# Two graph layers in one kernel: the adjacency matmuls of layer 1 two steps ahead of the attention matmuls, and word transpositions in one group

## The chip, the cores and the metric

One core of a Trainium2 chip runs the whole program. The engines that matter here are TensorE (PE), VectorE (DVE), ScalarE (ACT), GpSimd (POOL) and the queue of SyncE (SP), which issues every DMA. The metric is the device time of one execution in microseconds; of several runs the median counts.

## What is computed

A graph of N = 4096 nodes with D = 256 features and a dense 0/1 adjacency matrix `adj` goes through two layers. The reference, cut to what matters:

```python
# layer 0
a_norm = dinv * (adj + eye) * dinv
x = layernorm(x + relu((a_norm @ x + x) @ W + b))
# layer 1
type_sum = adj @ x                                     # "A": neighbour sums
e = where(adj != 0, exp(-leaky_relu(s_left[:, None] + s_right[None, :], 0.01)), 0)
attn = e / (sum(e, axis=1) + 1e-5)                     # "E": attention
x_a = attn @ (x @ W_sa);  x_b = type_sum @ W_gcnb + b_gcnb
gates = sigmoid(concat(type_sum, x) @ Wa.T + ba), ...
x = layernorm(x + sigmoid(gate_a * x_a + gate_b * x_b))
```

In the kernel both products of layer 1 are taken with x first, and the weights are applied to the 512-column results.

## The kernel before, in words

**Layer 0** goes through 32 row tiles of 128 nodes. Per tile ACT packs the 4096 adjacency values of a row into bytes (L555, four quarters), PE transposes the bytes as words (`turn`, L1092, two halves h = 0 and 1 of four 128x128 transpositions each, into two banks), ACT copies them out (L561), DVE makes floats of them (L769), and PE multiplies them with x (`sum_unit`, L1103, four units of eight matmuls). `turn_pooled` (L1111) and `product` (L1119, L1122) apply W. In `tile` (L1130) the order on PE is turn half 0, units 0 and 1 of the tile before, turn half 1, units 2 and 3, product.

**Layer 1** goes through 8 blocks of 512 target nodes, and in each block through 32 steps k of 128 source nodes. The names used below, for step k of a block:

- f(k): ACT unpacks 128x512 adjacency values to floats (L651). Four slots: f(k) waits until PE has done A(k-4).
- e(k): ACT computes an exponential into the one bank `e1x` (L655). It waits for em(k-1), since that bank is single.
- em(k): DVE forms the masked attention values (L893); POOL adds them up to the row sums (L514, L519).
- hi(k): ACT's rounded copy of em(k) (L664), issued in step k+1 behind e(k+1); lo(k): DVE's remainder (L902), issued behind em(k+1). Four slots each.
- A(k): four matmuls of 512 columns into the banks `accA` (L1193, L1194). They need f(k).
- E(k): six matmuls into the banks `accE`; four need hi(k) (L1204, L1205), the last two lo(k) (L1208).

At the end of a block the accumulators are moved out: ACT writes `otA_hi` (L697, two banks) and `otE_hi` (L703), DVE the remainders `otA_lo` and `otE_lo` (L911). Only then may the first A and E of the next block write those banks. The row sums are turned by four small fp32 matmuls, here called RS (`row_sums`, L1217). The finished block's four tiles are worked off in the steps of the next block: W(t), 24 matmuls of 256 or 258 columns (`weights`, L1232), behind steps 2, 8, 14 and 20, and then on DVE the gates, the weighted sum, the residual and the norm (L938 to L985) at fixed steps up to step 31.

No scheduler is at work: each engine's order is written out by hand, and semaphores hold it. Each engine's `block_steps` runs its 32 steps. Before the change PE issues A(k), E(k) in every step, RS ahead of step 31; ACT issues f(k), e(k), hi(k-1), and all four bank copies ahead of step 3; DVE issues em(k), lo(k-1), and its four remainders ahead of step 3. The sources `xs` come from DRAM in transfers of 1 MB, four steps each, in two slots.

Of the kernel before, what the change touches and what calls it, by code (L numbers as in the profile page):

```python
# [5 lines left out]
ALU = mybir.AluOpType  # L6
# [5 lines left out]
P = 128  # L12
# [8 lines left out]
XS_SLOTS = 2  # L21
# [8 lines left out]
AHEAD = 4  # L30
FIRST_SUMS = 8
# [6 lines left out]
def two_layer_graph_kernel(nc, x, adj, W0, b0, Wsa, asa, Wg, bg, Wa, ba, Wb, bb, out):  # L38
# [7 lines left out]
    ROUND = XS_SLOTS * PACK  # L46
# [8 lines left out]
    with ExitStack() as ctx:  # L55
# [60 lines left out]
        xs, _, at = sb("xs", [P, XS_SLOTS, PACK, 2 * D], F32R, at=a_raw)  # L116
# [177 lines left out]
        def _(sp):  # L294
# [69 lines left out]

            def xs_in(n, s):

                after(sp, s_step, PACK * (n - XS_SLOTS + 1))
                past(sp)
                T, i = group_of(s), s % XS_SLOTS
                sp.dma_start(flat(xs[:, i, :, :]).bitcast(F32), x1_dram[T * PACK * P:(T + 1) * PACK * P, :]  # L370
                             .rearrange("(p b) d -> p (b d)", b=PACK)).then_inc(s_xs[i], 16)
# [174 lines left out]
        def _(act):  # L546
# [98 lines left out]
            def step(n, sl, slot, k):  # L645
# [5 lines left out]
                act.activation(af[:, k % AF_SLOTS, :], chunk, ACT.Copy, bias=-ZERO).then_inc(s_af, 1)  # L651
                after(act, s_em, n)
# [36 lines left out]
            def high_parts(count):  # L689

                after(act, s_q, count * TPB)
                for c in range(KC):
                    if c == 0:
                        act.wait_ge(s_sum, 2 * count + 1)
                    else:
                        act.wait_ge(s_afu, (count + 1) * NT)
                    act.copy(otA_hi[:, c, :], accA[c][:, :]).then_inc(s_oh, 1)  # L697
                for c in range(KC):
# [41 lines left out]
        def _(dve):  # L740
# [164 lines left out]
            def low_parts(count):  # L905

                banks = [*zip(accA, (otA_hi, ) * KC, (otA_lo, ) * KC), *zip(accE, (otE_hi, ) * KC, (otE_lo, ) * KC)]
                for k, (acc_ps, hi, lo) in enumerate(banks):
                    c = k % KC
                    dve.wait_ge(s_oh, 2 * KC * count + 3 + k)  # L910
                    dve.tensor_tensor(lo[:, c, :], acc_ps[:, :], hi[:, c, :].bitcast(F32), ALU.subtract)\  # L911
                        .then_inc(s_ol, 1)

# [152 lines left out]
            low(NB * NT, 0)  # L1066
            sums(NB - 1)
            low_parts(NB - 1)
# [12 lines left out]
        def _(pe):  # L1081
# [48 lines left out]
            def tile(m, i):  # L1130

                for h in range(2):
                    if there(m):
                        turn(m, i, h)
                    for unit in (2 * h, 2 * h + 1):
                        if there(m - 1):
                            sum_unit(m - 1, (i - 1) % 2, unit)
                        if unit == 0 and there(m - 2):
                            turn_pooled(m - 2, i)
# [40 lines left out]
            def step(n, k, landed, start, stop, p):  # L1180

                i = k // PACK % XS_SLOTS
                tile = xs[:, i, k % PACK, :]
                hi = [tile[:, c * P:(c + 1) * P] for c in range(KC)]
                lo = [tile[:, D + c * P:D + (c + 1) * P] for c in range(KC)]
                if k % PACK == 0:
                    pe.wait_ge(s_xs[i], landed)
                pe.wait_ge(s_af, n + 1)
                a, eh, el = af[:, k % AF_SLOTS, :], ehi[:, k % EH_SLOTS, :], elo[:, k % EH_SLOTS, :]
# [105 lines left out]
```

## Time and profile before

| what | us |
|---|---|
| median of 3 runs | 1003.89 (1002.01 to 1004.25) |
| the profiled execution, own time | 1004.53 |
| its span, first to last instruction | 1002.7 |
| PE busy | 950.5 (95%) |
| DVE busy | 864.0 (86%) |
| ACT busy | 691.0 (69%) |
| POOL busy | 499.8 (50%) |
| share of the 16 DMA engines | about 0.9 in layer 0, 0.3 to 0.5 in layer 1 |

Layer 0 fills the span from 0 to 321 us, layer 1 the rest. An engine's busy share is an average over both; what follows reads single block changes and the stretches between them.

### The profile page before, as it was taken

How to read it: one execution, taken by the hardware profiler on the slowest of the kernel's cores; microseconds unless marked ns; L12 is line 12 of the kernel's file. 1: busy time of each engine (PE TensorE's matmuls, PEld its weight loads, DVE VectorE, ACT ScalarE, POOL GpSimd, SP SyncE). 2: the span in 40 equal slices, each digit the busy share in tenths (PEclk: the TensorE clock that was granted, in tenths of full speed). 3: DMA queues.
4: the chain of work that ended last, by engine and by line, in shares of the span. 5: the costliest groups of instructions: out<-in, count | busy, mean ns of one | idle time of the engine just before them, and what ended most of it. 6: DMA issues, size and time to landing. Idle time of an engine off the chain costs nothing. (4 is left out here: it accounts for less than half of the span.)

```text
span 1002.7 us, 18364 instructions
## 1 busy us (share of the span) xinstructions
PE 950.5 (95%) x4490; PEld 782.4 (78%) x4490; DVE 864.0 (86%) x1702; ACT 691.0 (69%) x1266; POOL 499.8 (50%) x547
## 2 busy tenths in 40 slices
PE   4889999999999989999999999999999999999993
PEld 3668888888888768888788788788878878878873
DVE  5488888888888978799799889979979989997986
ACT  6767666666663658776767777777777777777751
POOL 1233233223322657565656656656656665656661
PEclk9999999999999999999999999999999999999997
DMA  9999989888873344543344333333323334232421
GB/s 334 320 346 301 362 259 282 267 278 268 271 220 121 105 147 185 200 137 119 141 166 148 110 117 123 112 137 109 138 99 132 114 111 140 102 141 107 146 67 49
DMA packets 54042, 176.37 MB, mean 176 GB/s; under 512 B 6354, under 2 KB 20466, under 8 KB 45170
## 3 DMA queue, kind: packets, MB, share of 16 engines
q1 hardware_dynamic: 54002, 175.94, 52.2%
q8 instruction: 12, 0.20, 0.1%
q14 instruction: 28, 0.23, 0.1%
HBM read 159.12 MB, written 16.79 MB: 175 GB/s over the span
## 5 line engine op out<-in xcount | busy, mean ns | idle before, releaser
L519 POOL TENSOR_TENSOR acc<-acc,em 128x512 f32<-128x512 f32 x184 | 271.6, 1476 | 182.6 <-DVE w L956 82.4
L1103 PE MATMUL bank<-X,af 128*128 128x512 f32 x1024 | 261.0, 404 | 5.6 <-DVE X L744 4.8
L902 DVE TENSOR_TENSOR elo<-em,ehi 128x512 fp32r<-128x512 f32 x256 | 260.7, 1019 | 0.0
L893 DVE SCALAR_TENSOR_TENSOR em<-bank,qsr,af 128x512 f32<-128x512 f32 x256 | 190.6, 744 | 56.5 <-ACT bank L655 53.6
L1103 PEld LDWEIGHTS bank<-X,af 128*128 128x128 f32 x1024 | 187.9, 191 | 43.4 <-issue 5.6
L655 ACT ACTIVATE bank<-slB,nsr 128x512 f32 (+1 forms) x256 | 175.1, 684 | 53.8 <-DVE em L893 51.6
L651 ACT ACTIVATE af<-adjw 128x512 fp32r (+1 forms) x256 | 161.0, 629 | 65.6 <-PE bank L1194 61.5
L1193 PE MATMUL bank<-af,xs 128*128 128x512 f32 x512 | 202.2, 395 | 2.6 <-DVE otA_lo L911 2.6
L1204 PE MATMUL bank<-ehi,xs 128*128 128x512 f32 x512 | 201.7, 394 | 3.0 <-ACT ehi L664 2.6
L1205 PE MATMUL bank<-ehi,xs 128*128 128x512 f32 x512 | 200.7, 392 | 0.0
L1194 PE MATMUL bank<-af,xs 128*128 128x512 f32 x512 | 200.2, 391 | 0.0
L1208 PE MATMUL bank<-elo,xs 128*128 128x512 f32 x512 | 160.1, 394 | 1.9 <-DVE elo L902 1.8
L664 ACT CAST ehi<-em 128x512 fp32r<-128x512 f32 x256 | 155.1, 606 | 0.5 <-DVE em L893 0.5
L555 ACT ACTIVATE rowb<-raw 128x1024 uint8<-128x1024 f32 x128 | 135.1, 1057 | 14.8 <-DMA raw<-in_adj_dram 14.2
L484 POOL TENSOR_TENSOR vare<-mv,consts 128x1 f32<-128x1 f32 x64 | 24.8, 387 | 198.1 <-DVE mv L811 177.5
L1204 PEld LDWEIGHTS bank<-ehi,xs 128*128 128x128 f32 x512 | 96.5, 188 | 27.9 <-DVE otE_lo L911 3.5
L769 DVE TENSOR_SCALAR af<-adjw 128x1024 fp32r (+1 forms) x128 | 88.1, 693 | 34.2 <-PE bank L1103 16.0
L1193 PEld LDWEIGHTS bank<-af,xs 128*128 128x128 f32 x512 | 96.5, 188 | 24.8 <-DVE otA_lo L911 5.8
L1208 PEld LDWEIGHTS bank<-elo,xs 128*128 128x128 f32 x512 | 95.7, 189 | 25.5 <-DVE elo L902 6.0
L1205 PEld LDWEIGHTS bank<-ehi,xs 128*128 128x128 f32 x512 | 96.6, 189 | 19.9
L1194 PEld LDWEIGHTS bank<-af,xs 128*128 128x128 f32 x512 | 96.6, 189 | 18.6
L514 POOL TENSOR_TENSOR acc_first<-acc_first,em 128x512 f32<-128x512 f32 x48 | 78.1, 1628 | 44.6 <-DVE em L893 42.0
(97 smaller groups left out, 1044.4 us busy)
## 6 DMA issues: line engine op xcount, KB each, us to landing
raw<-in_adj_dram SPq DMA_DIRECT2D x128, 512.0 KB, 5.1
xs<-x_parts SPq DMA_DIRECT2D x64, 1024.0 KB, 4.8
x_parts<-x1p SPq DMA_DIRECT2D x32, 256.0 KB, 5.7
xe<-x_parts SPq DMA_DIRECT2D x32, 256.0 KB, 3.6
X_in<-in_x_dram SPq DMA_DIRECT2D x8, 512.0 KB, 8.7
xres<-in_x_dram SPq DMA_DIRECT2D x32, 128.0 KB, 4.0
adj_spill<-adjw SPq DMA_DIRECT2D x2, 2048.0 KB, 8.5
adjw<-adj_spill SPq DMA_DIRECT2D x2, 2048.0 KB, 9.7
```

The lines of the kernel that those rows point to most:

```text
L519: pool.tensor_tensor(acc[:, :], acc[:, :], em[:, k % EM_SLOTS, :], ALU.add).then_inc(s_rs, 1)
L651: act.activation(af[:, k % AF_SLOTS, :], chunk, ACT.Copy, bias=-ZERO).then_inc(s_af, 1)
L655: act.activation(e1x[:, :], sl, ACT.Exp, bias=nsr[:, T * PACK + b:T * PACK + b + 1], scale=SLOPE - 1.0).then_inc(s_e1, 1)
L664: act.copy(ehi[:, (k - 1) % EH_SLOTS, :], em[:, (k - 1) % EM_SLOTS, :]).then_inc(s_ehi, 1)
L893: dve.scalar_tensor_tensor(out=em[:, k % EM_SLOTS, :], in0=e1x[:, :], scalar=qsr[:, col:col + 1], in1=af[:, k % AF_SLOTS, :].bitcast(F32), ...
L902: dve.tensor_tensor(elo[:, (k - 1) % EH_SLOTS, :], em[:, (k - 1) % EM_SLOTS, :], ehi[:, (k - 1) % EH_SLOTS, :].bitcast(F32), ALU.subtract) ...
L1103: ins = pe.matmul(bank[i][:, :], af0[:, unit, j * P:(j + 1) * P], X[:, unit * JU + j, :], start=(unit == 0 and j == 0), stop=(unit == UNIT ...
L1193: pe.matmul(accA[c][:, :], hi[c], a, start=start, stop=False, skip_group_check=True)
L1194: ins = pe.matmul(accA[c][:, :], lo[c], a, start=False, stop=stop, skip_group_check=True)
L1204: pe.matmul(accE[c][:, :], hi[c], eh, start=start, stop=False, skip_group_check=True)
L1205: pe.matmul(accE[c][:, :], lo[c], eh, start=False, stop=False, skip_group_check=True)
L1208: ins = pe.matmul(accE[c][:, :], hi[c], el, start=False, stop=stop, skip_group_check=True)
```

## The change

In layer 1 the A matmuls run two steps ahead of E. PE's step k issues A(k+2) and then E(k); step 0 first issues A(0) and A(1), and the last two steps hold only E. ACT issues f(k+2) ahead of e(k), and three f in step 0. The bank copies are split: `otA_hi` and `otA_lo` stand ahead of step 1, `otE_hi` and `otE_lo` ahead of step 3 as before. RS moves from the place ahead of step 31 to the place ahead of step 1 of the next block, behind E(0). The sources come in halves, two steps each, in four slots; the memory is the same. In layer 0 both halves of `turn` stand together ahead of the four units. The core of the diff:

```diff
-XS_SLOTS = 2
+XS_SLOTS = 4
+HALF = 2
+LEAD = 2
+AHEAD_A = 1
@@ SP
+            def xs_half(n, h):
+                after(sp, s_step, HALF * (n - XS_SLOTS + 1))
...
+                sp.dma_start(flat(xs[:, i, :, :]).bitcast(F32), x1_dram[...][:, b * 2 * D:(b + HALF) * 2 * D])
             def xs_in(n, s):
-                after(sp, s_step, PACK * (n - XS_SLOTS + 1))
...
+                for a in range(PACK // HALF):
+                    xs_half(n * (PACK // HALF) + a, s * (PACK // HALF) + a)
@@ ACT
             def step(n, sl, slot, k):
+                if k == 0:
+                    for lead in range(LEAD):
+                        floats(n + lead, slot, lead)
+                if k + LEAD < NT:
+                    floats(n + LEAD, slot, k + LEAD)
                 after(act, s_em, n)
...
                 for k in range(NT):
+                    if k == AHEAD_A:
+                        high_A(p)
                     if k == AHEAD - 1:
-                        high_parts(p)
+                        high_E(p)
                     step(n0 + k, flat(slB[:, bass.ds(p, 1), :]), slot, k)
...
+            high_A(NB - 1)
             high(NB * NT, 0)
-            high_parts(NB - 1)
+            high_E(NB - 1)
@@ DVE
+                    if k == AHEAD_A:
+                        low_A(p)
                     if k == AHEAD - 1:
-                        low_parts(p)
+                        low_E(p)
...
             low(NB * NT, 0)
+            low_A(NB - 1)
+            low_E(NB - 1)
             sums(NB - 1)
-            low_parts(NB - 1)
@@ PE, layer 0
-                for h in range(2):
-                    if there(m):
+                if there(m):
+                    for h in range(2):
                         turn(m, i, h)
-                    for unit in (2 * h, 2 * h + 1):
...
+                for unit in range(UNITS):
@@ PE, layer 1
+            def step(n, k, landed, p):
+                if k == 0:
+                    for lead in range(LEAD):
+                        step_A(n + lead, lead, landed(lead), p)
+                if k + LEAD < NT:
+                    step_A(n + LEAD, k + LEAD, landed(k + LEAD), p)
+                step_E(n, k, p)
...
                 for k in range(NT):
-                    if k == NT - 1:
-                        row_sums(p + 1)
-                    step(n0 + k, k, c0 + 16 * (k // ROUND) + 16, k == 0, k == NT - 1, p)
+                    if k == 1:
+                        row_sums(p)
+                    step(n0 + k, k, lambda j: c0 + 16 * (j // ROUND) + 16, p)
...
+            row_sums(NB - 1)
```

ACT at the first block change, before: three steps of f (L651), e (L655), hi (L664), then the four bank copies.

```order
L651 ACTIVATE af<-adjw 128x512
L655 ACTIVATE bank<-slB,nsr 128x512
L664 CAST ehi<-em 128x512
L651 ACTIVATE af<-adjw 128x512
L655 ACTIVATE bank<-slB,nsr 128x512
L664 CAST ehi<-em 128x512
L651 ACTIVATE af<-adjw 128x512
L655 ACTIVATE bank<-slB,nsr 128x512
L664 CAST ehi<-em 128x512
L697 CAST otA_hi<-bank 128x512 x2
L703 CAST otE_hi<-bank 128x512 x2
L651 ACTIVATE af<-adjw 128x512
```

The same place after; f is now L661, e L674, hi L683, the bank copies L716 and L724.

```order
L661 ACTIVATE af<-adjw 128x512 x3
L674 ACTIVATE bank<-slB,nsr 128x512
L683 CAST ehi<-em 128x512
L716 CAST otA_hi<-bank 128x512 x2
L661 ACTIVATE af<-adjw 128x512
L674 ACTIVATE bank<-slB,nsr 128x512
L683 CAST ehi<-em 128x512
L661 ACTIVATE af<-adjw 128x512
L674 ACTIVATE bank<-slB,nsr 128x512
L683 CAST ehi<-em 128x512
L724 CAST otE_hi<-bank 128x512 x2
```

The copies of accA moved up by two steps; between them and the copies of accE now stand f(3) and f(4), and f(4) is the one whose slot A(0) of the new block must free. In before, the f nearest ahead of the copies was f(2).

PE around RS, before: the last two matmuls of E(30), RS, A(31), the beginning of E(31).

```order
L1208 MATMUL bank<-elo,xs 128x512 x2
L1217 MATMUL bank<-consts,acc 128x1 x4
L1193 MATMUL bank<-af,xs 128x512
L1194 MATMUL bank<-af,xs 128x512
L1193 MATMUL bank<-af,xs 128x512
L1194 MATMUL bank<-af,xs 128x512
L1204 MATMUL bank<-ehi,xs 128x512
```

After: the end of A(2), E(0), RS, the beginning of A(3).

```order
L1228 MATMUL bank<-af,xs 128x512
L1243 MATMUL bank<-ehi,xs 128x512
L1244 MATMUL bank<-ehi,xs 128x512
L1243 MATMUL bank<-ehi,xs 128x512
L1244 MATMUL bank<-ehi,xs 128x512
L1247 MATMUL bank<-elo,xs 128x512 x2
L1265 MATMUL bank<-consts,acc 128x1 x4
L1227 MATMUL bank<-af,xs 128x512
```

RS moved from the last step of a block to behind the first E of the next one; both E(31) and A(0), A(1), A(2) now stand ahead of it.

## Rows read from the trace of the kernel before

**Rows 1.** Busy time by stretch: us; PE, PEld, DVE, ACT, POOL; clock, DMA share, GB/s.

```profile
563.25:645.60 82.35, 80.59 (x377) 66.30 (x377) 74.08 (x118) 60.48 (x109) 51.06 (x39) 1.00 0.35 121
...
620.34:645.60 25.26, 24.14 (x112) 19.61 (x110) 24.42 (x37) 17.80 (x32) 16.40 (x14) 1.00 0.36 128
```

**Rows 2.** Groups on DVE, 563.25 to 645.60: busy, mean ns, idle before, releaser.

```profile
L902 DVE TENSOR_TENSOR elo<-em,ehi 128x512 fp32r<-128x512 f32 x33 | 35.1, 1062 | 0.0
L893 DVE SCALAR_TENSOR_TENSOR em<-bank,qsr,af 128x512 f32<-128x512 f32 x32 | 23.8, 743 | 6.7 <-ACT bank L655 6.2
```

**Rows 3.** Timeline of PE, one block change: start, us, instruction, idle before.

```profile
559.70 0.40 PE L1193 MATMUL bank<-af,xs 128*128 128x512 f32 x1
...
563.25 1.05 PE L1217 MATMUL bank<-consts,acc 128*128 128x1 f32 x8 [1.08 <-POOL acc L519]
...
567.34 0.50 PE L1193 MATMUL bank<-af,xs 128*128 128x512 f32 x1 [0.64 <-DVE otA_lo L911]
```

**Rows 4.** Timeline of PE, the steps behind it: A(1), A(2), W(0), A(3).

```profile
570.17 0.39 PE L1193 MATMUL bank<-af,xs 128*128 128x512 f32 x1
...
572.44 0.39 PE L1193 MATMUL bank<-af,xs 128*128 128x512 f32 x1
...
574.70 0.28 PE L1232 MATMUL bank<-Wsa_sb_hi,otE_hi 128*128 128x256 f32 x1
...
576.15 0.40 PE L1193 MATMUL bank<-af,xs 128*128 128x512 f32 x1
```

**Rows 5.** Timeline of DVE: lo(31), the remainders of accA, em(7), em(9).

```profile
562.22 1.45 DVE L902 TENSOR_TENSOR elo<-em,ehi 128x512 fp32r<-128x512 f32 x1
...
566.60 1.28 DVE L911 TENSOR_TENSOR otA_lo<-bank,otA_hi 128x512 fp32r<-128x512 f32 x2
...
578.60 0.75 DVE L893 SCALAR_TENSOR_TENSOR em<-bank,qsr,af 128x512 f32<-128x512 f32 x1 [2.39 <-ACT bank L655]
...
583.16 0.75 DVE L893 SCALAR_TENSOR_TENSOR em<-bank,qsr,af 128x512 f32<-128x512 f32 x1 [0.91 <-ACT bank L655]
```

**Rows 6.** Timeline of ACT, one step: f behind A(1), e, hi.

```profile
571.36 0.63 ACT L651 ACTIVATE af<-adjw 128x512 fp32r x1 [0.26 <-PE bank L1194]
571.89 0.67 ACT L655 ACTIVATE bank<-slB,nsr 128x512 f32 x1
572.51 0.61 ACT L664 CAST ehi<-em 128x512 fp32r<-128x512 f32 x1
```

**Rows 7.** Timelines: A(0) and em(2) of block 0, E(20), A(0) and W(0) of block 1.

```profile
321.30 0.40 PE L1193 MATMUL bank<-af,xs 128*128 128x512 f32 x1
...
322.26 0.74 DVE L893 SCALAR_TENSOR_TENSOR em<-bank,qsr,af 128x512 f32<-128x512 f32 x1
...
375.24 0.50 PE L1204 MATMUL bank<-ehi,xs 128*128 128x512 f32 x1 [1.51 <-ACT ehi L664]
...
402.66 0.40 PE L1193 MATMUL bank<-af,xs 128*128 128x512 f32 x1
...
410.18 0.28 PE L1232 MATMUL bank<-Wsa_sb_hi,otE_hi 128*128 128x256 f32 x1
```

**Rows 8.** Timelines at the end of block 7: lo(31) on DVE, the first W on PE.

```profile
974.21 0.68 DVE L902 TENSOR_TENSOR elo<-em,ehi 128x512 fp32r<-128x512 f32 x1
...
981.34 0.39 PE L1232 MATMUL bank<-Wsa_sb_hi,otE_hi 128*128 128x256 f32 x1 [1.77 <-DVE otE_lo L911]
```

**Rows 9.** Timeline of PE in layer 0: turn_pooled, eight matmuls, half a turn, sixteen matmuls.

```profile
205.47 0.38 PE L1111 MATMUL bank<-ident,pl 128*128 128x128 f32 x2
205.61 2.10 PE L1103 MATMUL bank<-X,af 128*128 128x512 f32 x8
207.54 0.60 PE L1092 MATMUL bank<-ident,rowb 128*128 128x128 f32 x4
207.90 3.92 PE L1103 MATMUL bank<-X,af 128*128 128x512 f32 x16
```

**Rows 10.** DMA issues of the sources: count, size, median us from issue to landing.

```profile
xs<-x_parts SPq DMA_DIRECT2D x64, 1024.0 KB, 4.8
```

More of the change, by code:

```diff
@@ L643, in tables, with floats @@
                     .then_inc(s_tabe, 1)
-            def step(n, sl, slot, k):
+            def floats(n, slot, k):
                 T, b = group_of(k // PACK), k % PACK
@@ L903, in low, with low_parts, low_A, low_E @@
                                   ehi[:, (k - 1) % EH_SLOTS, :].bitcast(F32), ALU.subtract).then_inc(s_elo, 1)
[L905 to L911, printed above, removed]
+            def low_parts(count, first, acc_ps, hi, lo):
+                for c in range(KC):
+                    dve.wait_ge(s_oh, 2 * KC * count + 3 + first + c)
+                    dve.tensor_tensor(lo[:, c, :], acc_ps[c][:, :], hi[:, c, :].bitcast(F32), ALU.subtract)\
                         .then_inc(s_ol, 1)
+            def low_A(count):
+                low_parts(count, 0, accA, otA_hi, otA_lo)
+            def low_E(count):
+                low_parts(count, KC, accE, otE_hi, otE_lo)
             def sums(count):
@@ L1177, in _, with source @@
             tile(NT, NT % 2)
[L1180 to L1187, printed above, removed]
+            def source(k):
+                tile = xs[:, k // HALF % XS_SLOTS, k % HALF, :]
+                return ([tile[:, c * P:(c + 1) * P] for c in range(KC)],
+                        [tile[:, D + c * P:D + (c + 1) * P] for c in range(KC)])
@@ L1188, in step, with step_A @@
+            def step_A(n, k, landed, p):
+                hi, lo = source(k)
+                if k % HALF == 0:
+                    pe.wait_ge(s_xs[k // HALF % XS_SLOTS], landed)
                 pe.wait_ge(s_af, n + 1)
-                a, eh, el = af[:, k % AF_SLOTS, :], ehi[:, k % EH_SLOTS, :], elo[:, k % EH_SLOTS, :]
+                a = af[:, k % AF_SLOTS, :]
                 for c in range(KC):
-                    if start and p is not None:
+                    if k == 0 and p is not None:
@@ L1192, in step @@
                         pe.wait_ge(s_ol, 2 * KC * p + 3 + c)
-                    pe.matmul(accA[c][:, :], hi[c], a, start=start, stop=False, skip_group_check=True)
-                    ins = pe.matmul(accA[c][:, :], lo[c], a, start=False, stop=stop, skip_group_check=True)
-                    if stop and c == 0:
+                    pe.matmul(accA[c][:, :], hi[c], a, start=(k == 0), stop=False, skip_group_check=True)
+                    ins = pe.matmul(accA[c][:, :], lo[c], a, start=False, stop=(k == NT - 1), skip_group_check=True)
@@ L1196, in step, with step_E @@
+                    if k == NT - 1 and c == 0:
                         ins.then_inc(s_sum, 1)
                 ins.then_inc(s_afu, 1)
+            def step_E(n, k, p):
+                hi, lo = source(k)
+                eh, el = ehi[:, k % EH_SLOTS, :], elo[:, k % EH_SLOTS, :]
                 pe.wait_ge(s_ehi, n + 1)
                 for c in range(KC):
-                    if start and p is not None:
+                    if k == 0 and p is not None:
                         pe.wait_ge(s_ol, 2 * KC * p + 3 + KC + c)
-                    if start and p is None and c == 1:
+                    if k == 0 and p is None and c == 1:
@@ L1203, in step @@
                         pe.wait_ge(s_pl, 2 * NT)
-                    pe.matmul(accE[c][:, :], hi[c], eh, start=start, stop=False, skip_group_check=True)
+                    pe.matmul(accE[c][:, :], hi[c], eh, start=(k == 0), stop=False, skip_group_check=True)
                     pe.matmul(accE[c][:, :], lo[c], eh, start=False, stop=False, skip_group_check=True)
@@ L1207, in step @@
                 for c in range(KC):
-                    ins = pe.matmul(accE[c][:, :], hi[c], el, start=False, stop=stop, skip_group_check=True)
-                    if stop and c == 0:
+                    ins = pe.matmul(accE[c][:, :], hi[c], el, start=False, stop=(k == NT - 1), skip_group_check=True)
+                    if k == NT - 1 and c == 0:
                         ins.then_inc(s_sum, 1)
                 ins.then_inc(s_step, 1)
+            def step(n, k, landed, p):
[5 more added lines that the diff above has]
+                step_E(n, k, p)
             def row_sums(count):
```

34 lines of the change are left out of this document (19 added, 15 removed).

## The prediction

> **What bounds the kernel now.** I read the busy time by stretch first. A middle block of layer 1 takes 82.35 us, PE is busy for 80.59 of it and DVE for 74.08 [rows 1]. By shares PE is the bound, but the shares hide the order in time. Of DVE's idle time in the block, 6.2 us wait for e on ACT [rows 2], and they all lie between 564 and 584 us. From em(9) at 583.16 on DVE never waits for another engine until lo(31), one block length after the one at 562.22 [rows 5]; in the last stretch before the block change it is busy for 24.42 of 25.26 us [rows 1]. So DVE starts behind W(0) with its full lead, loses it during the four epilogues, and is just in time at the end.
>
> The timeline of PE gives the rest. A step costs 2.27 us (570.17 to 572.44), a W 1.45 [rows 4] and 0.04 in the step behind it. 32 steps and four W are 72.5 + 6.0 = 78.5 us, so a block change costs 3.85 us: RS waits 1.08 us for POOL and runs 0.91, and A(0) waits 0.64 us for otA_lo, with three more short waits behind it [rows 3].
>
> **The loop to price.** Since DVE runs without a pause from em(9) to lo(31), and em(7) to em(9) are held by PE through the slots of f, a block's period closes on itself: lo(31) to W(0), W(0) to em(7), em(7) to em(9), em(9) to lo(31). Before: lo(31) ends at 563.67 [rows 5], W(0) begins at 574.70 [rows 4]: **11.03 us**. Then 3.90 to em(7), 4.56 to em(9), 62.86 to the next lo(31) [rows 5]; the four add up to 82.35.
>
> **What the change does to the last three terms: nothing.** f(k+2) waits for A(k-2), as f(k) waited for A(k-4), and both complete right ahead of E(k-4). Behind W(0) PE now issues A(5), E(3) instead of A(3), E(3), so em(7) starts as long behind W(0) as before. Behind em(9) the work of DVE is the same. But PE has two A fewer left at that point, 2 x 0.91 = 1.81 us. It arrives at E(31) that much earlier and waits for lo(31) there. The lead is spent, not gained.
>
> **The first term, walked through.** From the end of lo(31):
> - otA_lo of the first bank starts at once, since otA_hi is ready (A(31) stands three E ahead of it): 0.60, and 0.06 until PE starts [rows 3, 5]. Before, em(1), lo(0), em(2), lo(1) stood ahead of it: 3.67 us.
> - A(0): its second bank waits for the second remainder, 0.60 later, then 0.33 and 0.40 to its end: 1.33.
> - f(4) needs A(0)'s slot. It starts 0.12 behind it. ACT then issues e(2) 0.53 later, which runs 0.67 [rows 6]. em(2) follows 0.05 later, lo(1) 0.67 behind that, otE_lo 0.60 behind that, and needs 0.73 until PE starts E(0). hi(1) and otE_hi run beside this (0.53 + 0.62 + 0.6 + 0.6 from f(4)'s start, 2.35, against 2.52 when DVE comes to otE_lo). Together 3.25.
> - E(0) thus begins 0.66 + 1.33 + 0.12 + 3.25 = 5.36 us behind lo(31). A(1) and A(2) end 3.15 us behind A(0)'s start, at 3.8: PE stands idle for 1.6 us. This is the new wait: ACT, in order, holds the copies of accE behind an f that can't start before A(0) has ended.
> - E(0) 1.64 (its second bank waits 0.15 as A(0)'s did), RS 0.91 and 0.04, two steps 4.53 and 0.1 for the restart: 7.2.
>
> Sum **12.5 us, +1.5 per change**. The gain at A(0), 3.0 us, is eaten by three things: E(0) begins 0.5 us later, counted from lo(31), than in before (568.53, an estimate: A(0) at 567.34 and two waits of 0.6); RS, which lay in time that PE had to spare, now costs 0.95 in full. The bounds: if lo(1) meets a POOL addition, it takes 1.45 instead of 0.68, as lo(31) did [rows 5], +2.3; if em(2) and lo(1) overlap better, +0.9.
>
> The Trainium skill bears on this step. TensorE: Matmul & The Clock Gate, section on the architectural detail of the array, has ScalarE and VectorE take their instructions strictly in order. The trace agrees in what it shows: ACT stands idle at 571.36 for PE with nothing pulled ahead [rows 6]. Were it otherwise, the copies would pass f(4) and E(0) would not wait.
>
> **The six changes from block 1 on**: 6 x 1.5 = +8.8.
>
> **Block 0 and its end.** ACT now issues three f ahead of e(0): 2 x 0.53 = 1.1 us later into em(0). Then f(4) waits for A(0), which begins at 321.30 and takes 3 x 0.227 + 0.39; so f(4) begins at 322.5, e(2) at 323.0 and em(2) at 323.7 instead of 322.26 [rows 6, 7]: +1.5 us on DVE's chain, which is without slack to E(20) at 375.24 [rows 7]. There PE has two A less to do, -1.8. E(31) ends near 401.3, where before A(0) of block 1 began at 402.66 with RS behind it. Then A(0), and from f(4) on the same chain: W(0) at 412.8 instead of 410.18 [rows 7]: **+2.6** (1.0 without the shift at the start, 3.0 at most).
>
> **The tail.** Block 7 has no A(0) behind it. otA is moved out before lo(31); behind lo(31), which ends at 974.89, come 1.2 for otA_lo (DVE, in order), 1.3 for otE_lo, 0.05: W at 977.45 instead of 981.34 [rows 8]. RS runs beside it. **-3.9** (-3.0 to -4.2).
>
> **Layer 0.** Two transpositions cost 0.14 until the next matmul, and the eight matmuls behind them take 1.93 instead of 8 x 0.227 = 1.82; four cost 0.36 and the same 0.11 [rows 9]. So two more cost 0.22, that is 0.11 each, and only 0.03 of a group of four is not proportional. Grouping saves 0.03 at most per tile, under 1 us for 27 tiles: **-0.5** (-1 to +0.5: ACT must have all four quarters ready earlier; it is a tile ahead).
>
> **The sources.** A(2n) needs its half two steps earlier, the half's slot comes free two steps earlier too; 9.1 us lie between, and 1 MB needed 4.8 [rows 10]. Nothing. SP passes no further wait.
>
> **Sum**: 8.8 + 2.6 - 3.9 - 0.5 = **+7.0 us** on the profiled execution's own 1004.53. It lies 0.64 above the median of 1003.89, so I expect 1010.9. With all bounds: 1005 to 1016.
>
> **The rivals.**
> - *DVE is not fixed.* lo takes 1.06 us on average [rows 2], though it needs 0.68 when alone [rows 8]; 22 of them hold 8.4 us of stretch. If the new phases of POOL and DVE shed a quarter of it, PE sets the period: 78.5, RS 0.95, E(0)'s wait 1.9, A(0)'s 0.3, so 81.7, -0.7 per change. With block 0, tail and layer 0: -0.7 x 6 + 2.6 - 3.9 - 0.5 = -6.0, 998 (994 to 1002). For it: the stretch is there. Against it: the orders on POOL and DVE are unchanged from em(9) on. This is the other side: from 1.9 us less between em(9) and lo(31) on, DVE no longer decides. The Trainium skill, SBUF — State Buffer, on the two separate sides, says that an operation of DVE with two SBUF inputs and one of GpSimd exclude each other for a whole instruction; the row of 1.45 against 0.68 agrees.
> - *The waits at the change vanish, as PE's busy share suggests.* 82.35 becomes 79.5 for six changes, -17.1; W(0) of block 1 comes at 410.9, +0.7; with tail and layer 0 the sum is -20.8, 983. It needs otE_lo ready when A(2) ends, 1.6 us earlier than the order on ACT lets it, and DVE faster. The Trainium skill, Perfetto Trace Analysis, on optimizing matmuls, asks that groups rotate through banks so that moving one out overlaps the next group; that holds here for accA alone.
> - *In between*, half of E(0)'s wait gone or part of the stretch: 1002 to 1006.
> - *PE's clock falls* in the longer gaps (two of 1.6 to 1.9 us within 5 us). Rows show 1.00, that is 2.4 GHz, over a whole block with gaps of 1.1 and 0.6 [rows 1, 3]. A fall that stretches the steps into the loop costs 0.5 to 1.5 per change: 1014 to 1020.
>
> **Chances.** Forecast 0.64, DVE not fixed 0.16, waits vanish 0.06, in between 0.09, clock 0.05. A measurement here tells apart about 0.2%, 2 us. Faster than 1001.9 holds the second and third: 0.22. The same: the in-between and the lower edge of the forecast, 0.10. Slower: 0.68. The range for 8 in 10 goes from the middle of the second case to the forecast's upper bound: 998 to 1016.
>
> **What the profile after would show.** Period of a block 83.8 (81.7, 79.5 in the rivals). PE: a wait of about 1.9 us at E(31) for lo, none for POOL ahead of RS, and 1.6 us at E(0) for otE_lo. ACT: f(4) waiting for A(0). DVE without idle time from em(9) to lo(31). W(0) of block 1 near 412.8, the last block's first W 2.5 us behind lo(31). In layer 0 eight transpositions in a row, 0.8 us. I am wrong if DVE idles in the second half of a block, or if E(0) follows A(2) without a gap.

## The result, and the profile after

| what | before | after |
|---|---|---|
| median of 4 runs each, us | 1002.95 (1001.93 to 1004.25) | 1016.16 (1015.45 to 1018.23) |
| the profiled execution, own time | 1004.53 | 1015.45 |
| its span | 1002.7 | 1013.7 |

The ratio is 1.0132 (95% interval 1.0120 to 1.0145): 13.2 us slower. The forecast was slower by 7.0, 1010.9, with a range that ended at 1016. The two profiled executions are 10.9 us apart; it is these that the terms below add up to. That of after is the fastest of its four: the mean granted clock is 0.985 in it and 0.982 in the other three. An execution that takes over 1.5% longer than the fastest of its kernel counts as slow and is left out of the ratios, which matters below for the run with less work on DVE alone.

The page of after, its engines:

```profile
PE 954.3 (94%) x4490; PEld 785.4 (77%) x4490; DVE 859.0 (85%) x1702; ACT 686.6 (68%) x1266; POOL 499.7 (49%) x547
```

No engine's busy time has moved by more than about 5 us, and this line shows nothing of what went wrong. The stretches from one W(0) to the next, and from the last of them to the first W behind block 7, show it (busy time of PE, PEld, DVE, ACT, POOL; granted clock, DMA share, GB/s):

```profile
408.83:492.64 83.81, 80.79 (x377) 66.19 (x376) 74.30 (x117) 59.95 (x109) 51.01 (x40) 1.00 0.42 145
492.64:576.56 83.92, 80.89 (x378) 66.19 (x377) 73.97 (x117) 60.15 (x109) 51.10 (x40) 1.00 0.43 145
576.56:663.68 87.12, 84.13 (x378) 68.72 (x377) 73.98 (x117) 60.12 (x109) 51.45 (x40) 0.96 0.35 115
663.68:747.64 83.96, 80.97 (x377) 66.19 (x376) 74.03 (x117) 60.06 (x109) 50.74 (x39) 1.00 0.36 118
747.64:834.71 87.07, 84.07 (x378) 68.71 (x376) 73.97 (x117) 60.14 (x109) 51.43 (x40) 0.96 0.34 114
...
918.62:991.03 72.41, 71.55 (x340) 59.34 (x338) 66.03 (x106) 48.48 (x88) 43.68 (x35) 1.00 0.32 102
```

Four blocks take 83.8 to 84.0 us (the one left out 83.91), the 83.8 of the forecast. Two take 3.2 more. In these PE is busy for 3.2 us longer with the same number of matmuls, DVE for no longer, and the mean clock is 0.96 instead of 1.00. So the block changes hold two different losses, and each has its own rows.

**A block change at full clock.** PE in after, from E(31) to W(0) (start, duration, instruction, idle time before it); it answers to [rows 3] and [rows 4]:

```profile
562.18 0.50 PE L1243 MATMUL bank<-ehi,xs 128*128 128x512 f32 x1 [0.72 <-ACT ehi L683]
...
563.97 0.73 PE L1247 MATMUL bank<-elo,xs 128*128 128x512 f32 x2 [0.59 <-DVE elo L926]
564.64 0.49 PE L1227 MATMUL bank<-af,xs 128*128 128x512 f32 x1
...
569.44 0.50 PE L1243 MATMUL bank<-ehi,xs 128*128 128x512 f32 x1 [1.72 <-DVE otE_lo L933]
...
571.09 0.95 PE L1265 MATMUL bank<-consts,acc 128*128 128x1 f32 x8
...
576.56 0.28 PE L1280 MATMUL bank<-Wsa_sb_hi,otE_hi 128*128 128x256 f32 x1
```

RS no longer waits for POOL, and A(0) no longer waits: it follows the last matmul of E(31). In their place PE waits 0.72 and 0.59 us inside E(31) and 1.72 us at E(0). What it waits for there, on ACT and on DVE:

```profile
566.03 0.63 ACT L661 ACTIVATE af<-adjw 128x512 fp32r x1 [1.28 <-PE bank L1228]
566.57 0.68 ACT L674 ACTIVATE bank<-slB,nsr 128x512 f32 x1
...
567.69 1.06 ACT L724 CAST otE_hi<-bank 128x512 fp32r<-128x512 f32 x2
```

```profile
562.44 1.47 DVE L926 TENSOR_TENSOR elo<-em,ehi 128x512 fp32r<-128x512 f32 x1
563.84 1.27 DVE L933 TENSOR_TENSOR otA_lo<-bank,otA_hi 128x512 fp32r<-128x512 f32 x2
...
567.43 0.75 DVE L917 SCALAR_TENSOR_TENSOR em<-bank,qsr,af 128x512 f32<-128x512 f32 x1 [1.07 <-ACT bank L674]
568.10 0.68 DVE L926 TENSOR_TENSOR elo<-em,ehi 128x512 fp32r<-128x512 f32 x1
568.70 1.28 DVE L933 TENSOR_TENSOR otE_lo<-bank,otE_hi 128x512 fp32r<-128x512 f32 x2
```

This is the chain that the prediction walked through: f(4) stands for 1.28 us behind the end of A(0), e(2) and em(2) follow it, and only then come lo(1) and the remainder of accE. E(0) begins 5.53 us behind the end of lo(31) (563.91) and W(0) 12.65; the forecast had 5.36 and 12.5. The other three terms of the loop are 3.90, 4.56 and 62.83 us, as before.

**A block change with the clock at half.** The next one in the same trace, again PE:

```profile
653.36 0.50 PE L1243 MATMUL bank<-ehi,xs 128*128 128x512 f32 x1 [1.70 <-DVE otE_lo L933]
...
655.34 1.70 PE L1265 MATMUL bank<-consts,acc 128*128 128x1 f32 x8
...
658.33 0.63 PE L1228 MATMUL bank<-af,xs 128*128 128x512 f32 x1
658.75 0.63 PE L1243 MATMUL bank<-ehi,xs 128*128 128x512 f32 x1
...
661.31 0.44 PE L1227 MATMUL bank<-af,xs 128*128 128x512 f32 x1
```

The wait at E(0) is nearly the same, 1.70 us. But 1.2 us behind it the matmuls lie 0.43 us apart instead of 0.23, RS takes 1.70 instead of 0.95, and this lasts until 661.3. The granted clock over that stretch is 0.56 on average:

```profile
655.30:662.20 6.90, 6.90 (x23) 5.75 (x22) 2.80 (x5) 2.43 (x5) 3.60 (x3) 0.56 0.00 0
```

The same lies at 825 us. Each of the two costs 3.2 us in full, since W(0) starts the loop.

The kernel before has such falls too, behind a shorter wait. Its wait for POOL ahead of RS is 1.08 us in [rows 3] and 1.12 here, and behind two of its changes, this one and the next, the matmuls lie 0.43 us apart for some 3 us:

```profile
810.27 1.05 PE L1217 MATMUL bank<-consts,acc 128*128 128x1 f32 x8 [1.12 <-POOL acc L519]
...
812.90 0.63 PE L1204 MATMUL bank<-ehi,xs 128*128 128x512 f32 x1
```

Most of that time is hidden, as A(0) waits for otA_lo behind it: W(0) comes 11.29 us behind lo(31) here and 11.83 at the next change, for 11.05 at the four changes ahead of them.

**Layer 0 went the other way.** PE in the third tile, before and then after: it waits for `pl`, the pooled rows of a tile, which DVE makes.

```profile
57.15 0.44 PE L1111 MATMUL bank<-ident,pl 128*128 128x128 f32 x2 [2.21 <-DVE pl L783]
57.34 3.24 PE L1103 MATMUL bank<-X,af 128*128 128x512 f32 x8
```

```profile
56.74 0.44 PE L1142 MATMUL bank<-ident,pl 128*128 128x128 f32 x2 [1.32 <-DVE pl L807]
56.93 3.45 PE L1134 MATMUL bank<-X,af 128*128 128x512 f32 x14
```

Before, a wait of 2.21 us is followed by eight matmuls in 3.24 us, which take 2.10 in [rows 9]: the clock has fallen. After, with the four transpositions of the second half ahead of it, 1.32 us of the wait are left, and fourteen matmuls take 3.45. From the second product to the third, the trace of before and that of the kernel with the turns together alone (below) give:

```profile
51.68:64.98 13.30, 11.09 (x46) 8.89 (x47) 11.76 (x36) 9.52 (x20) 5.54 (x13) 0.87 0.92 336
```

```profile
53.38:64.59 11.21, 9.62 (x46) 7.69 (x47) 10.27 (x32) 9.41 (x19) 5.24 (x12) 1.00 0.95 334
```

The grouping thus takes away one fall of the clock, 2.1 us. From then on a tile takes 9.11 us instead of 9.14 and 9.18 in turn, 1.4 us over the tiles that follow. The last 0.4 us of layer 0 lie ahead of the second product and are chance: over all fourteen profiled executions the third tile's `pl` comes at 56.7 to 60.4 us with the turns together and at 57.2 to 61.0 in the old order.

**The sum, by the profiled executions:**

| stretch | forecast, us | measured, us |
|---|---|---|
| layer 0, to A(0) of block 0 | -0.5 | -3.9 (317.41 for 321.30) |
| from there to W(0) of block 1 | +2.6 | +2.5 (91.42 for 88.88) |
| six periods, to W(0) of block 7 | +8.8 | +14.9 (509.79 for 494.88) |
| from there to the first W behind block 7 | -3.9 | -3.9 (72.41 for 76.28) |
| behind it, to the end | 0 | +1.3 (22.67 for 21.36) |
| together | +7.0 | +10.9 |

The +14.9 are +9.5 of work and waits (83.90 for 82.32 us, six times), +6.4 of the two falls, and -1.0 since before had two small ones of its own in its last periods (82.57 and 83.08 us). The +1.3 at the end is chance as well: one and the same kernel, that with the early copies, took 21.3 us there in one execution and 22.8 in another.

### The profile page after: what moved, and what is told of

Read it like the earlier page. It is cut to its first block, busy times and chain, and to the rows that moved or that the text cites. A ratio compares the mean times of both kernels' runs of the same rounds, so it can differ in the third digit from the quotient of the medians.

```text
span 1013.7 us, 18542 instructions
## 1 busy us (share of the span) xinstructions
PE 954.3 (94%) x4490; PEld 785.4 (77%) x4490; DVE 859.0 (85%) x1702; ACT 686.6 (68%) x1266; POOL 499.7 (49%) x547
## 4 chain that ended last, share of the span: by engine, by line
PE 63%; DVE 19%; issue 9%; ACT 3%; SPq 1%; DMA 1%; DVEq 1%; ACTq 0%; POOL 0%; POOLq 0%
PE bank L1134 22%; DVE elo L926 8%; PE bank L1247 7%; PE bank L1227 7%; PE bank L1243 7%; PE bank L1228 6%; PE bank L1244 6%; PE bank L1280 3%; DVE em L917 3%; PE bank L1123 2%; ACT bank L674 1%; DMA raw<-in_adj_dram 1%; PE bank L1150 1%; SPq L310 1%; DVE r L999 1%
## 5 line engine op out<-in xcount | busy, mean ns | idle before, releaser
L1134 PE MATMUL bank<-X,af 128*128 128x512 f32 x1024 | 252.8, 400 | 5.7 <-DVE X L768 5.2
L1134 PEld LDWEIGHTS bank<-X,af 128*128 128x128 f32 x1024 | 190.1, 191 | 44.3 <-issue 5.9
L661 ACT ACTIVATE af<-adjw 128x512 fp32r (+1 forms) x256 | 159.1, 627 | 88.9 <-PE bank L1228 84.6
L674 ACT ACTIVATE bank<-slB,nsr 128x512 f32 (+1 forms) x256 | 174.6, 682 | 53.8 <-DVE em L917 51.5
L683 ACT CAST ehi<-em 128x512 fp32r<-128x512 f32 x256 | 154.9, 605 | 0.0
```

The source lines that it names most:

```text
L674: act.activation(e1x[:, :], sl, ACT.Exp, bias=nsr[:, T * PACK + b:T * PACK + b + 1], scale=SLOPE - 1.0).then_inc(s_e1, 1)
L683: act.copy(ehi[:, (k - 1) % EH_SLOTS, :], em[:, (k - 1) % EM_SLOTS, :]).then_inc(s_ehi, 1)
L1134: ins = pe.matmul(bank[i][:, :], af0[:, unit, j * P:(j + 1) * P], X[:, unit * JU + j, :], start=(unit == 0 and j == 0), stop=(unit == UNIT ...
```

## The experiments

All ratios are to the kernel before on the same chip; a number without a unit is a ratio.

### The copies of accE one step earlier

```diff
-                    if k == AHEAD - 1:
+                    if k == AHEAD - 2:
                         high_E(p)
...
-                    if k == AHEAD - 1:
+                    if k == AHEAD - 2:
                         low_E(p)
```

> The changed kernel with the copies and remainders of accE (otE_hi, otE_lo) ahead of step 2 instead of step 3, so ahead of f(4), which waits for A(0). Theory 1 (a block's period is the loop lo(31), A(0), f(4), otE, E(0), RS, W(0), em(9), DVE without a pause, lo(31)): otE_lo is ready before A(2) ends, the wait of 1.7 us at E(0) goes, W(0) comes 1.7 to 1.8 us earlier behind lo(31), the period falls from 83.9 to 82.2, 7 changes give 12 us: 1004, and 998 if the two falls of the clock (3.2 us each) go with the wait. Rival (the wait at E(0) has another cause than the order on ACT): E(0) still waits over 1 us, 1012 to 1016.

Measured: 0.9903 (0.9879 to 0.9928), 995.62 us, faster than before. PE and ACT at the block change:

```profile
563.12 0.49 PE L1227 MATMUL bank<-af,xs 128*128 128x512 f32 x1
...
567.40 0.95 PE L1265 MATMUL bank<-consts,acc 128*128 128x1 f32 x8
```

```profile
563.12 1.07 ACT L724 CAST otE_hi<-bank 128x512 fp32r<-128x512 f32 x2
564.50 0.63 ACT L661 ACTIVATE af<-adjw 128x512 fp32r x1 [0.31 <-PE bank L1228]
```

The copies now run ahead of f(4), and PE goes from A(0) to RS with no wait at all. The periods are 81.7 to 81.8 us, 2.15 less than in after and 0.45 below the 82.2 expected (0.3 of that is E(0), which takes 1.36 us for 1.65 when it does not begin behind a wait), and the clock stays up at every change. So the cause of the wait at E(0) is the place of the copies on ACT, behind an f that needs A(0).

### RS in the gap ahead of E(0)

```diff
+                if k == 0 and p is not None:
+                    row_sums(p)
                 step_E(n, k, p)
...
-                    if k == 1:
-                        row_sums(p)
```

> The changed kernel with RS ahead of E(0), in the wait of 1.7 us, instead of behind it. Theory 1: RS then costs nothing and its 0.95 us leave the path from lo(31) to W(0): 7 x 0.95 = 6.6 us, 1009.5; less if the shorter gap spares falls of the clock, 1003. Rival (PE's place of RS doesn't matter, since PE has slack against DVE): 1016.

Measured: 1.0017 (0.9999 to 1.0035), 1007.93 us. PE:

```profile
569.32 0.95 PE L1267 MATMUL bank<-consts,acc 128*128 128x1 f32 x8
571.18 0.50 PE L1243 MATMUL bank<-ehi,xs 128*128 128x512 f32 x1 [0.91 <-DVE otE_lo L933]
```

RS fills half of the gap, E(0) begins when it did, and a period is 82.9 to 83.0 us, 0.95 less. Two periods are 84.6, with half clock behind the change, half as long as in after. The ratio lies between the two values that the theory gave with and without such falls (1009.5 and 1003 us are ratios of 1.0065 and 1.0000).

### Less work on DVE

```diff
-                    dve.scalar_tensor_tensor(out=w[:, t % 2, :], in0=bgB[:, :], scalar=gr[:, t % 2, 1:2],
+                    dve.scalar_tensor_tensor(out=w[:, t % 2, 0:32], in0=bgB[:, 0:32], scalar=gr[:, t % 2, 1:2],
...
-                    dve.scalar_tensor_tensor(out=r[:, i, :], in0=xe[:, i, D:2 * D], scalar=0.5, in1=r[:, i, :],
+                    dve.scalar_tensor_tensor(out=r[:, i, 0:32], in0=xe[:, i, D:D + 32], scalar=0.5, in1=r[:, i, 0:32],
```

> The changed kernel with two DVE operations of each epilogue (the bias into w, the low part of the residual into r) on 32 instead of 256 columns, so those parts are left out of the output's other columns. That takes 0.6 to 0.7 us of DVE work from each of four epilogues, 2.6 us per block. Theory 1: DVE sets the stretch from em(9) to lo(31), so PE's waits at E(31) (0.7 for hi, 0.6 for lo) go and the period falls by 1.3 us: 7 blocks give 9 us, 1007. Rival (PE sets the period): no change, 1016.

Measured: 0.9998 (0.9957 to 1.0040) from the five runs that count, of 999.15 to 1012.03 us with a median of 1006.32; the median of all eight is 1010.85. In the trace four periods are 82.25 to 82.32 us, 1.6 less than in after for an expected 1.3; the waits at E(31) are gone, as expected, and the way from em(9) to lo(31) takes 61.2 us for 62.8. Two periods are 85.5, each with half clock behind the change. That DVE's work sets the loop is shown by the first four; the falls hide it in the time.

### The gap filled with matmuls

```diff
+                if k == 0 and p is not None:
+                    pe.wait_ge(s_qr, p * TPB) if not isinstance(p, int) or p > 0 else None
+                    for j in range(7):
+                        pe.matmul(bank[5][:, :], Wsa_hi[:, j % KC, 0:P], Wsa_hi[:, :, :], start=True, stop=True,
+                                  skip_group_check=True)
                 step_E(n, k, p)
```

> The changed kernel with seven matmuls of constants, 512 columns, into an unused bank between A(2) and E(0), 1.6 us of PE work in the wait of 1.7 us. Theory on the clock: the gap ahead of E(0) is what makes the granted clock fall to half in two blocks (3.2 us each); filled, the falls there go and the period stays at 83.9: 1010. Rival 1 (the falls have nothing to do with this gap): falls stay, 1016 to 1017. Rival 2: PE loses time at E(0) by the filler, up to 0.2 per change, 1017.

Measured: 1.0063 (1.0040 to 1.0086), 1012.23 us, with 1.0132 for after. PE:

```profile
570.64 1.75 PE L1262 MATMUL bank<-Wsa_sb_hi 128*128 128x512 f32 x7
572.50 0.50 PE L1243 MATMUL bank<-ehi,xs 128*128 128x512 f32 x1
```

Seven more matmuls, whose result nobody reads, and the kernel is faster than after: all six periods are 83.8 to 83.9 us, with the clock at 1.00. The trace is one execution, but the mean granted clock says the same of all four: 0.991 to 0.993, for 0.982 to 0.985 in the four of after. So the 3.2 us of the two long periods are the clock's, and PE's idle time ahead of them is its cause.

### The turns together, alone

```diff
-                for h in range(2):
-                    if there(m):
+                if there(m):
+                    for h in range(2):
                         turn(m, i, h)
-                    for unit in (2 * h, 2 * h + 1):
+                for unit in range(UNITS):
```

> The kernel before with one part of the change alone: in layer 0 both halves of the turn stand together ahead of the four units. Theory from the trace of after (a tile takes 9.106 us instead of 9.163): 27 x 0.057 = 1.5 us less, ratio to before 0.9985, tile period 9.11 us. The prediction's term: 0.5 us less (0.03 a tile at most), ratio 0.9995. Rival: the 1.5 us belong to the other changed places or to a clock fall that lies elsewhere; then the tile period stays 9.16 us and the ratio 1.000. Layer 1 is that of before: periods near 82.3.

Measured: 0.9975 (0.9961 to 0.9988), 1004.68 us, -2.5 us. The tile is 9.11 us, as in after; the row from the second to the third product stands above, 11.21 us at full clock. All eleven profiled executions with the turns together have 11.2 us there, and the three with the old order 13.3, 13.3 and 13.0. So it isn't chance: the order of before has this fall every time, the other never. From the third tile's `pl` on, layer 0 is 3.5 us shorter than in the trace of before (260.7 for 264.2); the theory had 1.5, the prediction 0.5; the interval, 1.2 to 3.9 us, holds the first two. The whole profiled execution is no shorter than that of before (its span is 1003.3 us for 1002.7): layer 0's start and the end, which differ from execution to execution, took it back.

### RS moved, alone

```diff
-                    if k == NT - 1:
-                        row_sums(p + 1)
+                    if k == 1:
+                        row_sums(p)
...
+            low_parts(NB - 1)
             sums(NB - 1)
-            low_parts(NB - 1)
```

> The kernel before with RS alone moved behind E(0) of the next block (at the end of block 7 it runs behind the last E). Theory of the loop: RS's wait for POOL ahead of A(31) cost nothing, since DVE sets the time of lo(31) and A(0) waits for the remainders either way; RS now stands with its full 0.95 us between E(0) and W(0). Period 82.3 + 0.9 = 83.2, seven changes, +6.5 us, ratio 1.006. Rival (the share of PE decides): the wait of 1.08 us for POOL goes and RS costs the same 0.95 wherever it stands, so a period is 1.1 us shorter, -7 us, ratio 0.993. In the loop's view lo(31) and W(0) lie 12.0 us apart (11.03 before).

Measured: 1.0118 (1.0090 to 1.0145), 1018.81 us, for an expected 1.006. The direction is the loop's, the size is not. Two periods and PE at A(0):

```profile
496.61:581.23 84.62, 81.74 (x377) 67.53 (x376) 74.06 (x117) 60.52 (x109) 51.01 (x40) 0.98 0.41 143
581.23:667.64 86.41, 83.53 (x378) 68.86 (x376) 74.05 (x117) 60.50 (x109) 51.36 (x40) 0.96 0.34 115
```

```profile
571.58 0.50 PE L1193 MATMUL bank<-af,xs 128*128 128x512 f32 x1 [2.88 <-DVE otA_lo L911]
```

With RS gone, its own time, its wait for POOL and the 0.64 us ahead of A(0) have become one wait of 2.88 us there, and behind it the clock falls at all six changes from block 1 on.

### A lead of one step

```diff
-LEAD = 2
+LEAD = 1
```

> The kernel after with a lead of one step instead of two. The only f that waits for A(0) is then f(4), issued in step 3, behind the copies of accE; ahead of these copies stands f(3), whose slot A(31) has freed. Theory: the wait at E(0) comes from the copies being held behind f(4), which waits for A(0). Without it E(0) follows A(1) after a gap of about 1.1 us or less, lo(31) to W(0) is 11.85 instead of 12.65, the period 83.1, and the half clock behind the gap goes or becomes shorter: seven changes x 0.8 and two falls of 3.2 less, ratio to after about 0.990, to before about 1.003. Rival: the copies are late because DVE comes late to otE_lo, whatever f waits for; then the period stays 83.9, ratio to before 1.007 to 1.013.

Measured: 1.0099 (1.0072 to 1.0126), 1018.25 us, for an expected 1.003. Two periods, and PE at E(0):

```profile
496.75:580.03 83.28, 80.61 (x377) 66.27 (x376) 74.00 (x117) 60.12 (x109) 50.65 (x39) 1.00 0.44 146
580.03:666.47 86.44, 83.76 (x378) 68.78 (x376) 73.99 (x117) 60.17 (x109) 51.34 (x40) 0.96 0.37 116
```

```profile
572.91 0.50 PE L1243 MATMUL bank<-ehi,xs 128*128 128x512 f32 x1 [1.96 <-DVE otE_lo L933]
```

At full clock the period is 83.3, for an expected 83.1, and 0.65 below that of after: the part of the wait that comes from f(4) is as large as thought. The gap was expected to shrink and has grown, from 1.72 to 1.96 us, because one A less (0.91 us) stands in it. Four of six periods have the long fall. The first half of the expectation held; the second, that the half clock would go or become shorter, is refuted. The falls stand behind the gap, as in after; no run fills the gap of this kernel.

### RS inside the last E

The copies as in the first experiment, and:

```diff
+                if k == NT - 1:
+                    row_sums(0 if p is None else p + 1)
                 pe.wait_ge(s_elo, n + 1)
```

> The kernel after with the copies of accE one step earlier (as in the run with early copies) and RS put between the four matmuls of E(31) that need hi(31) and the two that need lo(31). PE waits there for lo(31) in any case, so RS should cost little of its 0.95 us if POOL has the row sums ready. Theory: 0.5 us a block less than with early copies alone (81.2 instead of 81.7), ratio to before 0.987 against the 0.990 of that run. Rival: POOL's last addition ends later than lo(31), RS waits for it and holds E(31) back; then the period is 81.7 or more and the ratio 0.990 or above.

Measured: 0.9897 (0.9872 to 0.9922), 998.15 us. Four periods are 80.9 to 81.0 us, 0.8 less than with early copies alone, and two are 82.6 with half clock behind the change. The gain of RS's new place is real, but the falls took 3.3 us of it, and the end of block 7 took more: RS waits 1.36 us for POOL there and holds back E(31) and with it the copies of accE, so that the last stretch is 74.5 us instead of 72.4. That is the rival of the expectation, true at this one change.

### The same, with the wait at E(31) filled

```diff
+                if k == NT - 1 and p is not None:
+                    after(pe, s_qr, (p + 1) * TPB)
+                    for j in range(3):
+                        pe.matmul(bank[5][:, :], Wsa_hi[:, j % KC, 0:P], Wsa_hi[:, :, :], start=True, stop=True,
+                                  skip_group_check=True)
                 step_E(n, k, p)
```

> The run with RS in the last E, with three more matmuls of 256 columns into a bank free at that time (their result is not used), from block 1 on ahead of E(31), where PE waited 0.73 us for hi(31). Theory of the clock: in the run without them two of six periods were 82.6 instead of 81.0 us, with the granted clock at half for 3.4 us directly behind the waits at E(31); with the waits filled the clock stays, all periods are 80.9 to 81.0, 3.2 us less, ratio to before 0.9865. Rival: the falls have another cause (RS itself, eight matmuls of one column); then two periods of 82.6 stay and the ratio is 0.990. If the three matmuls come out as an addition, every period is 0.3 us longer or more.

(The extra matmuls had 512 columns, here and in the run with RS moved and the gap filled, not 256 as the two expectations say.) Measured: 0.9863 (0.9845 to 0.9880), 994.20 us, for an expected 0.9865; the fastest kernel of all. One period, and PE at the change:

```profile
571.33:652.25 80.92, 80.83 (x381) 67.05 (x379) 74.78 (x118) 60.13 (x109) 50.84 (x39) 1.00 0.39 124
```

```profile
559.13 0.84 PE L1264 MATMUL bank<-Wsa_sb_hi 128*128 128x512 f32 x3
...
561.26 1.05 PE L1272 MATMUL bank<-consts,acc 128*128 128x1 f32 x8
562.18 0.71 PE L1249 MATMUL bank<-elo,xs 128*128 128x512 f32 x2
```

All periods are 80.8 to 80.95 us, at full clock, hardly shorter than those at full clock in the run without the filling (80.9 to 81.0). PE is busy for 80.83 of 80.92, but that doesn't make it the bound: the three extra matmuls fill what was a wait, and DVE still goes from em(9) to lo(31) in 62.86 us without waiting for another engine. Only the way from lo(31) to W(0) has become shorter, 9.6 us for 11.03 in before and 12.65 in after. Whether RS itself has a part in the falls of the run without the filling was not tested apart.

### RS back at its old place

```diff
-                    if k == 1:
-                        row_sums(p)
+                    if k == NT - 1:
+                        row_sums(p + 1)
```

> The kernel after with RS back at its old place, ahead of step 31, so that the A matmuls run ahead and the copies are split, but RS is not moved. RS waits there for POOL (about 0.4 us ahead of lo(31)'s end, as in before), takes 0.95, and only then come the 0.9 us of E(31) that need hi(31), and its last two. E(31) ends about 1.9 us behind lo(31) instead of 0.7; A(0), f(4), the copies and E(0) follow as before, and RS is gone behind E(0). Theory of the loop: + 1.2 - 0.95, period 84.1 to 84.2 where the clock stays, ratio to before 1.010 to 1.015 with two or three falls. Rival (RS was the part that cost): moving it back takes its 0.95 us out, since PE waits at E(31) anyway: period 83.0, ratio 1.003.

Measured: 1.0180 (1.0156 to 1.0205), 1026.45 us, the slowest. A period at full clock, one with a fall, and PE ahead of E(31):

```profile
498.00:582.04 84.04, 80.33 (x377) 66.42 (x376) 74.02 (x117) 60.09 (x109) 51.08 (x40) 1.00 0.43 144
582.04:667.68 85.64, 81.92 (x377) 67.69 (x376) 74.02 (x117) 60.09 (x109) 51.06 (x40) 0.98 0.36 117
```

```profile
568.87 1.05 PE L1265 MATMUL bank<-consts,acc 128*128 128x1 f32 x8 [1.99 <-POOL acc L529]
```

At full clock the period is 84.04, for an expected 84.1 to 84.2. But four of six have a fall (85.6 to 86.7), for two or three expected, and the ratio lies above the expectation. Each of these changes holds two long gaps, the 1.99 us ahead of RS and 1.72 at E(0). So moving RS was worth 0.1 us a block at full clock in this kernel, while it cost 0.95 in the kernel before.

### RS moved alone, with the gap filled

```diff
+                    if k == 0:
+                        after(pe, s_qr, p * TPB)
+                        for j in range(10):
+                            pe.matmul(bank[5][:, :], Wsa_hi[:, j % KC, 0:P], Wsa_hi[:, :, :], start=True, stop=True,
+                                  skip_group_check=True)
```

> The kernel before with RS moved alone, and from block 1 on ten more matmuls of 256 columns (their result is not used) in the gap of 2.88 us ahead of A(0), where PE waits for otA_lo. Without them the periods were 84.3 to 84.6 and 86.4 us, with half the clock behind every change for 3.4 or 6.8 us, and the ratio 1.0118. Theory: of the 2.0 us a block over before only RS's 0.95 are work, and the rest is the clock; with the gap filled all periods are 83.2 to 83.3 us, the sum + 6.5 us, ratio 1.006. Rival: the rest is a longer chain (otA_lo, E(0)); then the periods stay at 84.4 with the clock at full speed, ratio 1.012.

Measured: 1.0036 (1.0024 to 1.0049), 1011.59 us. One period and PE:

```profile
581.85:665.11 83.26, 82.70 (x387) 68.09 (x386) 74.06 (x117) 60.45 (x109) 51.03 (x40) 1.00 0.35 120
```

```profile
570.52 2.45 PE L1258 MATMUL bank<-Wsa_sb_hi 128*128 128x512 f32 x10
573.56 0.50 PE L1193 MATMUL bank<-af,xs 128*128 128x512 f32 x1 [0.59 <-DVE otA_lo L911]
```

All six periods are 83.2 to 83.3 us, as expected to a tenth: RS's 0.95 and nothing else. The filling took 0.8% off (1.0118 to 1.0036). The ratio is lower than the 1.006 expected; the last stretch, from W(0) of block 7 to the first W behind it, is 73.77 us instead of 76.28, since this kernel's end also has the remainders of the banks ahead of the sums, which the expectation left out.

### The early copies once more

> The kernel with the copies of accE one step earlier, unchanged, on the same chip as the filled version, so that the two can be compared: ratio to before 0.990, periods 81.7 to 81.8 us, no half clock between the first and the last block change. Rival: this chip's clock falls at some changes; then two or more periods are 83.4 us or longer and the ratio is 0.993 or above.

Measured: 0.9894 (0.9879 to 0.9909), 998.07 us, beside 994.20 of the filled version on the same chip. The periods are 81.7 to 81.8 us and no clock falls at a change.

## Why the prediction missed

**Held: the loop.** That DVE sets the block's period, and that A running ahead is spent on waits at E(31), was right. The four terms are the measured ones (12.65 us for 12.5, 3.90, 4.56 and 62.83 for 3.90, 4.56 and 62.86, and periods of 83.8 to 84.0 for 83.8). Where two operations of DVE's epilogue were narrowed, the period fell by 1.6. The new wait at E(0) was named with its cause and size (1.6 forecast, 1.72 measured), and the run with early copies shows the cause: take the copies out from behind f(4), and wait and loss are gone. With them out of the way the change even gains (81.75 us a block for 82.35), so the loss came from the place of the copies. It is what ACT's strict order predicts, for which the prediction cited the Trainium skill, TensorE: Matmul & The Clock Gate. (Of the "three things" that eat the gain at A(0) the prediction names two, 0.5 and 0.95 us; these two are its +1.5.)

**Held: block 0 and the tail.** +2.5 for +2.6, -3.9 for -3.9, with the first W 2.5 us behind lo(31) (988.5 to 991.0).

**Failed: the clock.** The step is the rival "PE's clock falls in the longer gaps", with 0.5 to 1.5 us a change and a chance of 0.05: the sum puts it at nothing. The runs showed 6.4 us in its place, half clock for some 6 us behind two of the six waits at E(0). Its size was right on average only: 6.4 us over six changes is 1.1 each, but they came as 3.2 us at two changes and nothing at four. That the time of 1016 lies in its 1014 to 1020 is in part luck, since layer 0 gave 3.4 us back that it doesn't have. The argument against it was that [rows 1, 3] show 1.00 over a block with gaps of 1.08 and 0.64 us. But the gaps that the prediction itself worked out were 1.9 and 1.6, so that row could not speak for them; and it is the row of one change. In the same trace the clock fell behind two other changes of the same kind, with a wait of 1.12 us (810.27 above), and in layer 0 there are 2.21 us of idle PE at 57.15 and behind them eight matmuls at half speed.

**Failed: layer 0.** The bound of 0.03 us a tile for what grouping saves came from one pair of rows [rows 9] and was too low: 9.16 to 9.11 is 0.05 a tile, 1.4 us instead of 0.5. And the wait for `pl` was not seen to be one in which the clock falls; that is 2.1 us more.

**A detail that missed.** PE was to wait 1.9 us for lo(31); it waits 0.72 for hi(31) and 0.59 for lo(31). No term hung on it, since A(0) starts by lo(31) either way.

**The errors add up.** From +7.0: +0.7 for the six changes at full clock, +6.4 for the falls, -1.0 for those that before had, -0.9 and -2.1 for layer 0, +1.3 behind the first W, where the clock is at half 1.5 us behind it in after (992.5 for a first W at 991.03) and 5 us in before (986.4 for 981.34), and some -0.4 ahead of the second product. Together +11.0, the measured difference of the spans. The errors have both signs: 8.4 us upward stand against 4.4 downward, so the miss of 4 us in the profiled execution makes the forecast look better than its terms were.

The Trainium skill, same page, section on HAM oscillation, tells of a kernel that waits once per tile, lets the clock fall in each wait and pays each time, and advises to arrange the loop so that PE stays busy. The traces here agree in kind, but not every wait was followed by a fall: waits of 1.7 to 2.9 us, once per block, had half clock behind them at two to six of six changes.

**What stays open.** Which of several equal changes gets the fall. In after it is two of six with a wait of 1.7 us each; with a lead of one step four of six with 1.96; in the run with RS at its old place four of six with 1.99; with 2.88 all six. Shorter waits had it too: 1.12 us ahead of RS in before at two changes, and 0.73 us at E(31) with RS close behind it, in the run with RS inside the last E, at two of six; but the 0.7 and 0.6 us at E(31) with the early copies never. No run here tells what selects them, so the length of a gap alone does not forecast a fall.

## What to carry to other kernels

Price each new idle gap of PE twice: once as the gap, and once as what the matmuls behind it cost at half clock, and take the rows for the second from wherever in the trace PE has waited as long, in whatever stage, and from every repetition of it: one repetition at full clock says little. A gap that can't be closed can be filled with matmuls nobody reads, if a bank is free; here this gave 7 us of 13 back. And where an in-order engine must both free a buffer and feed a loop, look which of the two is queued behind a wait for the very work that the buffer holds up: moving two copies and their remainders by one step turned +1.3% into -1.0%.

## What the runs showed of the hardware

- A wait of PE of 1.70 us, of which the page's busy shares show nothing, was followed by some 6 us at half clock, with RS at 1.70 us for 0.95 and matmuls 0.43 us apart for 0.23.
- Seven extra matmuls of 512 columns in the gap made the kernel 0.7% faster than without them (1.0063 for 1.0132, each to the kernel before on its own chip).
- Gaps of the same length differ from change to change within one run: 1.72 us without a fall at 569, 1.70 us with one at 653.
- Moving four transpositions ahead of a wait in layer 0 changed it from 2.21 to 1.32 us. The fall of the clock behind it was there in all three executions with the old order (waits of 1.90 to 2.21 us) and in none of the eleven with the new one (0.83 to 1.45 us).
